# Expanding the convolution's filter rows inside the convolution stage, one group of four channels at a time

## The chip, the cores and the metric

One core of a Trainium2 chip runs the whole program. The metric is the device time of one execution in microseconds (us). Engines are called PE (TensorE matmul), PEld (TensorE weight load), DVE (VectorE), ACT (ScalarE), POOL (GpSimd) and SP (SyncE, which here only issues DMAs). Sixteen DMA engines serve the core. 1 KB is 1024 bytes in the rows of the DMA issues.

## The reference, cut to what matters

Two transformer-like layers work on x, of shape (32, 56, 56, 128). Layer 0 is windowed attention and a mixture of eight experts (top 2). Layer 1 is a focal modulation with three depthwise convolutions, and then a recurrent feed-forward part. The change touches the three convolutions of layer 1 and how their filters are prepared:

```
y = x @ Wf + bf                      # q (C), context (C), 4 gates
ctx = y[..., C:2*C]
for l in range(3):                   # kernels of 3x3, 5x5, 7x7, one per channel
    ctx = gelu(depthwise_conv_same(ctx, k[l]))
    total += ctx * gate[..., l:l+1]
total += gelu(mean over pixels of ctx) * gate[..., 3:]
```

## The kernel before

The program is a chain of six stages, each with its own buffers and semaphores: attention, experts, focal input, convolution, focal output, recurrent. A stage starts when the one before it has ended. Inside a stage each engine runs its own list of steps, and engines meet at semaphores. `hold(eng, sem, value, ticks)` is a wait on a semaphore.

**Filters.** A depthwise filter is run on PE as a product with a band matrix (a Toeplitz matrix). It is made in three moves. (1) In the expert stage the taps are put into a zeroed vector per channel, `gvec`, and stored once to DRAM as `gvec_dram` (128 channels). (2) `expand_taps` copies windows of that vector from DRAM to DRAM into `rows_dram`: for each channel 128 rows of `T_ALL` = 1152 numbers (256 + 384 + 512, for the three filter sizes, k = 0, 1, 2), each row shifted by one. Before, `rows_dram` holds all 128 channels. One call issues one DMA for `BATCH` = 16 channels, one k and one quarter (32 rows): access patterns of 16 x 32 rows x 256, 384 or 512 numbers. There are 8 x 3 x 4 = 96 such DMAs (`EXPANDS`), and SP issues one in each of the expert stage's steps 4 to 99 of 112 (`taps`, L664 to L675), ahead of that step's load. (3) In the convolution stage `load_taps_of(k, n)` (L1412) loads the rows of two channels into the SBUF tile `toep[k]` (128 partitions).

**Expert stage** (L572, N = 112 steps of 896 pixels). In step n SP does, in this order: `taps`, then the load of `xin` for step n + 3 (when DVE has freed its buffer, that is at about the start of step n), then it waits for the results of step n and stores them. DVE reads the `xin` of step n + 3 for its layer statistics (L817) late in step n, between its products for step n; its list is in order, so a late load stops DVE there. SP's list is unrolled (`straight_steps`).

**Convolution stage** (L1354). N = 64 steps of two channels; NG = 32 groups of `QUAD` = 4 channels, so a group lasts two steps, an even and an odd one. PE works three steps deep: in step n it does the first filter of channels n (`first_filter(n, 0)`, then `first_filter(n, 1)` for the two halves of the images), the second filter of n - 1 and the third of n - 2. Pictures come in by group: `load_pictures(g, half)` loads four channels for half of the images into `cin`, of which there is one buffer. Since the odd step needs channels 2 and 3 of it while the next group is being loaded, ACT copies them into `later` (`keep_later`, L1532, 64 copies in all), and the load of group g + 1 is asked for in the even step of group g, when the first filter has read channels 0 and 1 and `later` is made.

SP's list in step n is: (even n) the two picture loads; `load_taps_of(0, n + 2)`; (even n) four stores of a finished group from `out` to `ctx_all`, each of 28 partitions; when the third filter of step n - 2 is done, `load_taps_of(2, n)`; when the second filter of step n - 1 is done, `load_taps_of(1, n + 1)`. All these DMAs, like the expansion, go out on the one queue that SP issues on (q1).

Of the kernel before, what the change touches and what calls it, by code (L numbers as in the profile page):

```python
# [22 lines left out]
P = 128  # L23
# [62 lines left out]
def straight_steps(count, unroll, step):  # L86

    for n in range(count):
        step(Step(0, unroll, n), n, n - count)
# [41 lines left out]
def dram(ap, offset, dims):  # L134

    return bass.AP(ap.tensor, offset, [list(d) for d in dims])
# [435 lines left out]
def expert_stage(nc, B, x1, router_w, router_b, expert_w, expert_b, erank, ident, x2, kernels, gvec_dram, rows_dram):  # L572
# [18 lines left out]
    with S.ctx:  # L591
# [59 lines left out]
        def _(sp):  # L651
# [12 lines left out]
            def taps(first, last):  # L664

                if first == 1:
                    sp.wait_ge(taps_zero, 1)
                    load_taps(sp, gvec, kernels, taps_in)
                if first == 2:
                    sp.wait_ge(taps_in, 16 * sum(TAPS))  # L670
                    sp.dma_start(gvec_dram, gvec[:]).then_inc(gvec_out, 16)
                if first == 4:
                    sp.wait_ge(gvec_out, 16)
                if 4 <= first < 4 + EXPANDS:
                    expand_taps(sp, gvec_dram, rows_dram, first - 4, rows_made)  # L675

# [12 lines left out]

            straight_steps(N, U, step)  # L690
            for s in range(4):
                sp.wait_ge(x2_out[s], 16 * ((N + 3 - s) // 4))
            sp.wait_ge(rows_made, 16 * EXPANDS)

# [644 lines left out]
OWN = IMG // 2  # L1339
BATCH = 16  # L1340
EXPANDS = C // BATCH * len(TAPS) * 4


def expand_taps(eng, gvec_dram, rows_dram, part, sem):

    batch, k, quad = part // 4 // len(TAPS), part // 4 % len(TAPS), part % 4
    first, wide = quad // 2 * FROM + quad % 2 * ROW, P * BLOCKS[k]
    eng.dma_start(dram(rows_dram, (batch * BATCH * P + quad * SEG) * T_ALL + T_OFF[k],
                       [(P * T_ALL, BATCH), (T_ALL, SEG), (1, wide)]),
                  dram(gvec_dram, batch * BATCH * G_ALL + G_OFF[k] + P - 1 - first,  # L1350
                       [(G_ALL, BATCH), (-1, SEG), (1, wide)])).then_inc(sem, 16)


def convolution_stage(nc, B, c0, gates, gap_mask, ctx_all, gvec_dram, rows_dram):  # L1354
# [8 lines left out]
    with S.ctx:  # L1363
# [4 lines left out]
        cin = S.sb("cin", [P, B, PER, EVEN])  # L1368
        later = S.sb("later", [P, B, 2, EVEN])
        c1 = S.sb("c1", [P, 2, 2, B, EVEN])  # L1370
# [14 lines left out]
        zeroed, gates_in = S.sem("zeroed"), S.sem("gates_in")  # L1385
        c0_in, later_out = S.sems("c0_in", 2), S.sems("later_out", 2)
        toep_in = [S.sems(f"toep{k}_in", 2) for k in range(3)]
# [17 lines left out]
        def _(sp):  # L1405
# [6 lines left out]
            def load_taps_of(k, n):  # L1412

                at = 2 * n * P * T_ALL + T_OFF[k]
                sp.dma_start(toep[k][:, n % 2, :, :], dram(rows_dram, at, [(T_ALL, P), (P * T_ALL, 2), (1, P * BLOCKS[k])]))\
                  .then_inc(toep_in[k][n % 2], 16)
# [4 lines left out]
            for n, k in ((1, 0), (0, 1), (1, 1), (0, 2), (1, 2)):  # L1421
                load_taps_of(k, n)

            for n in range(N + 3):
                if n < N:
                    for half in range(2):
                        if n % 2 == 0 and n + 2 < N:
                            hold(sp, first_made[half], n + 1, ticks)
                            hold(sp, later_out[half], n // 2 + 1, ticks)
                            load_pictures(n // 2 + 1, half)  # L1430
                    if n + 2 < N:
                        hold(sp, first_made[1], n + 1, ticks)
                        load_taps_of(0, n + 2)
# [43 lines left out]
        def _(act):  # L1477
# [53 lines left out]

            def keep_later(n, half):  # L1532

                hold(act, c0_in[half], 16 * (n // 2 + 1), ticks)
                act.activation(later[:, images(half), :, :].rearrange("p b c i -> p b (c i)"),
                               cin[:, images(half), 2:4, :].rearrange("p b c i -> p b (c i)"), ACT.Copy).then_inc(later_out[half], 1)

            for n in range(N + 3):
# [8 lines left out]
                if 0 <= n - 1 < N:  # L1547
                    second_gelu(n - 1, 0)
                if n < N and n % 2 == 0:
                    keep_later(n, 0)  # L1550
                    keep_later(n, 1)
                if 0 <= n - 2 < N:
# [64 lines left out]
        def _(pe):  # L1617
# [39 lines left out]
            def first_filter(n, half, first):  # L1657
                if n.slot(2):
                    hold(pe, later_out[half], n.turn(2, 1, 1), ticks)
                else:  # L1660
                    hold(pe, c0_in[half], n.turn(2, 16, 16), ticks)
                if half == 0:
# [3 lines left out]
                else:  # L1666
                    hold(pe, first_out[0], n.val(1, 1), ticks)
                tiles = [(cin, later)[n.slot(2)][:, images(half), ch, :] for ch in range(2)]
                within(0, n, half, [p1[:, ch, :] for ch in range(2)], tiles,
# [840 lines left out]
def metaformer_program(nc, B, a):  # L2510
# [11 lines left out]
    gram = scratch("gram", C, C + 1)  # L2522
    taps = scratch("gvec_dram", C, G_ALL), scratch("rows_dram", C, P, T_ALL)
    attention_stage(nc, B, a["x_windows"], a["w_qkv_t"], a["w_proj_t"], a["b_proj"], a["rpb_rev"],
# [79 lines left out]
```

## Time and profile before

| | us |
|---|---|
| median of three runs | 8317.11 |
| the three runs | 8313.68, 8317.71, 8317.11 |
| the profiled execution: its own time | 8313.68 |
| its span, first to last instruction | 8311.7 |

The profile is of one execution. In it the expert stage lies from about 1850 to 3725 us, the focal input stage to 4323, the convolution stage to 5545, the focal output stage to about 6450, the recurrent stage to the end. Over the span PE is busy 92%, DVE 74%, POOL 72%, ACT 59%. DMA share is the mean busy share of the 16 DMA engines; as packets of one engine can overlap, it goes somewhat above 1.

### The profile page before, as it was taken

How to read it: one execution, taken by the hardware profiler on the slowest of the kernel's cores; microseconds unless marked ns; L12 is line 12 of the kernel's file. 1: busy time of each engine (PE TensorE's matmuls, PEld its weight loads, DVE VectorE, ACT ScalarE, POOL GpSimd, SP SyncE). 2: the span in 40 equal slices, each digit the busy share in tenths (PEclk: the TensorE clock that was granted, in tenths of full speed). 3: DMA queues.
4: the chain of work that ended last, by engine and by line, in shares of the span. 5: the costliest groups of instructions: out<-in, count | busy, mean ns of one | idle time of the engine just before them, and what ended most of it. 6: DMA issues, size and time to landing. Idle time of an engine off the chain costs nothing. (4 is left out here: it accounts for less than half of the span.)

```text
span 8311.7 us, 429190 instructions
## 1 busy us (share of the span) xinstructions
PE 7679.7 (92%) x164847; PEld 4671.6 (56%) x164847; DVE 6156.1 (74%) x20999; ACT 4874.3 (59%) x15781; POOL 5978.8 (72%) x7343
## 2 busy tenths in 40 slices
PE   7999999979999999988979999979999799999999
PEld 6777777764444444436753333327777555555555
DVE  7999999979999999988856777758888322222222
ACT  5666666655556565558975555536666444444444
POOL 8988888868888888878966666647777444444444
PEclk9999999989999999999989999989999899999999
DMA  1222222222333333317885555558888122222222
GB/s 52 58 57 59 58 58 57 59 58 79 103 105 109 102 106 109 101 59 247 305 267 149 157 165 163 164 136 227 236 227 223 53 58 58 58 58 58 58 58 53
DMA packets 836452, 948.56 MB, mean 114 GB/s; under 512 B 329994, under 2 KB 701067, under 8 KB 812812
## 3 DMA queue, kind: packets, MB, share of 16 engines
q1 hardware_dynamic: 835404, 942.12, 39.7%
q14 instruction: 383, 3.14, 0.1%
q10 hardware_dynamic: 576, 1.84, 0.1%
q8 instruction: 89, 1.46, 0.1%
HBM read 574.02 MB, written 445.22 MB: 123 GB/s over the span
## 5 line engine op out<-in xcount | busy, mean ns | idle before, releaser
L988 PE MATMUL moe_pe_out<-moe_we,moe_xnT 128*128 128x512 f32 x3136 | 1475.2, 605 | 150.4 <-DVE moe_acc L882 143.4
L2343 ACT ACTIVATE rec_yT<-rec_ph 128x16 f32<-128x16 f32 x6272 | 869.8, 183 | 946.7 <-PE rec_ph L2476 942.3
L784 ACT ACTIVATE moe_scaled<-moe_pe_out,moe_gate 128x128 f32<-128x128 f32 x3136 | 891.9, 367 | 653.7 <-PE moe_pe_out L988 651.7
L2476 PEld LDWEIGHTS rec_ph<-rec_yT,rec_vt 128*32 128x32 f32 x50160 | 793.8, 108 | 688.4 <-ACT rec_yT L2343 582.1
L2476 PE MATMUL rec_ph<-rec_yT,rec_vt 128*32 128x16 f32 x50160 | 1088.7, 192 | 17.8 <-issue 7.5
L988 PEld LDWEIGHTS moe_pe_out<-moe_we,moe_xnT 128*128 128x128 f32 x3136 | 544.6, 190 | 910.5 <-issue 909.1
L2390 DVE COPY rec_xT<-rec_pin 128x512 f32<-128x512 f32 x196 | 135.6, 692 | 1212.1 <-PE rec_pin L2437 1212.1
L1633 PE MATMUL conv_p<-conv_c,conv_toep 32*32 32x432 f32 (+3 forms) x20480 | 960.9, 532 | 9.2 <-DVE conv_out L1598 4.7
L307 POOL TENSOR_SCALAR att_xn<-att_xin,att_mv,att_rstd 128x128 f32<-128x128 f32 x1024 | 882.0, 871 | 54.1 <-POOL att_rstd L303 54.1
L722 POOL TENSOR_TENSOR moe_paired<-moe_scaled 128x256 f32<-128x256 f32 x784 | 582.7, 743 | 164.1 <-ACT moe_scaled L784 138.3
L2318 POOL TENSOR_SCALAR rec_xn<-rec_xin,rec_mv,rec_rstd 128x127 f32<-128x127 f32 x784 | 634.1, 821 | 41.5 <-POOL rec_rstd L2315 41.5
L2313 POOL TENSOR_SCALAR rec_rstd<-rec_mv 128x4 f32<-128x4 f32 x196 | 45.7, 233 | 845.4 <-DVE rec_mv L2385 807.3
L1633 PEld LDWEIGHTS conv_p<-conv_c,conv_toep 32*32 32x32 f32 (+1 forms) x20480 | 310.1, 105 | 609.8 <-issue 604.2
L1472 POOL TENSOR_TENSOR conv_g<-conv_c,conv_gate 128x448 f32<-128x448 f32 x256 | 330.6, 1311 | 435.7 <-ACT conv_c L1515 435.7
L715 POOL TENSOR_SCALAR moe_xn<-moe_xin,moe_mv,moe_rstd 128x127 f32<-128x127 f32 x560 | 483.9, 864 | 0.4 <-POOL moe_rstd L709 0.4
L1954 ACT ACTIVATE mod_z<-mod_xin,mod_nmean,mod_rstd_x 112x128 f32<-112x128 f32 x896 | 368.8, 483 | 171.3 <-DVE mod_nmean L2060 171.0
L330 ACT ACTIVATE att_prT<-att_pb 128x512 f32<-128x512 f32 x512 | 287.7, 597 | 233.6 <-PE att_pb L519 233.6
L1464 POOL TENSOR_TENSOR conv_g<-conv_c,conv_gate 128x448 f32<-128x448 f32 x256 | 394.2, 1570 | 27.0 <-ACT conv_c L1496 27.0
L312 POOL TENSOR_TENSOR att_xin<-att_xin,att_bproj 128x512 f32<-128x512 f32 x256 | 389.2, 1520 | 21.4
L730 POOL TENSOR_TENSOR moe_others<-moe_paired 128x128 f32<-128x128 f32 x784 | 360.4, 460 | 21.9 <-DVE moe_acc L927 4.2
L540 PE MATMUL att_pb<-att_wproj,att_oT 128*128 128x128 f32 x2048 | 297.7, 289 | 72.9 <-ACT att_oT L330 72.9
L1568 DVE TENSOR_REDUCE conv_pooled<-conv_c 128x32 f32<-128x896 f32 x128 | 139.0, 1086 | 286.2 <-ACT conv_c L1496 286.2
(213 smaller groups left out, 19726.1 us busy)
## 6 DMA issues: line engine op xcount, KB each, us to landing
c<-foc_cs SPq DMA_DIRECT2D x128, 448.0 KB, 7.9
conv_cin<-c SPq DMA_DIRECT2D x64, 896.0 KB, 7.3
att_xin<-x_windows SPq DMA_DIRECT2D x512, 98.0 KB
moe_xin<-x SPq DMA_DIRECT2D x112, 448.0 KB, 6.3
x<-moe_acc SPq DMA_DIRECT2D x112, 448.0 KB, 2.8
foc_xin<-x SPq DMA_DIRECT2D x32, 1568.0 KB, 8.5
q<-foc_qs SPq DMA_DIRECT2D x32, 1568.0 KB, 8.4
ctx_all<-conv_out SPq DMA_DIRECT2D x128, 392.0 KB
```

What stands on the lines that cost most here:

```text
L307: ins = pool.tensor_scalar(xn[:, a, t, :], xin[:, s, t, :], mv[:, a, t, 0:1], rstd[:, a, t:t + 1], ALU.subtract, ALU.mult)
L312: pool.tensor_tensor(xin[:, s, :, :], xin[:, s, :, :], bproj[:].unsqueeze(1).to_broadcast([P, PAIRS, C]), ALU.add).then_inc(bproj_added, 1)
L715: pool.tensor_scalar(xn[:, a, t, 0:C - 1], xin[:, n.slot(4), t, 0:C - 1], mv[:, a, t, 0:1], rstd[:, a, t:t + 1], ALU.subtract, ALU.mult).t ...
L722: pool.tensor_tensor(paired[:, b, :, :], scaled[:, b, 0:2, :], scaled[:, b, 2:4, :], ALU.add)\
L784: ins = act.activation(scaled[:, b, e, :], pe_out[:, b, 1, e * C:(e + 1) * C], ACT.Identity, scale=g)
L988: pe.matmul(pe_out[:, b, half, :], xnT[:, n.slot(2), t, :], we[:, half * 4:half * 4 + 4, :].rearrange("d e c -> d (e c)"), start=True, sto ...
L1464: ins = pool.tensor_tensor(g1[:, s, ch, images(half), :], c1[:, s, ch, images(half), :], gate[:, 0, images(half), :], ALU.mult)
L1633: return pe.matmul(bank[quad(to_half, to_row), 0:WIDE].rearrange("p (b i) -> p b i", i=EVEN)[:, :, i0:i1], toep[k][rows, n.slot(2), ch, at ...
L1954: ins = act.activation(z[:, b, t, 0:C], xin[:, m.slot(2), GRP * c + t, :], ACT.Identity, bias=nmean[:, b, t:t + 1], scale=rstd_x[:, b, t:t ...
L2318: ins = pool.tensor_scalar(xn[:, a, t, 0:C - 1], xin[:, n.slot(4), t, 0:C - 1], mv[:, a, t, 0:1], rstd[:, a, t:t + 1], ALU.subtract, ALU.mult)
L2343: act.activation(yT[:, a, column(t, half)], ph[:, a, half, sums(t)], ACT.Sigmoid).then_inc(moved[half], 1)
L2476: ins = pe.matmul(ph[r:r + 32, n.slot(2), half, sums(t)], vt[:, r:r + 32], before, start=False, stop=True, skip_group_check=True)
```

## The change

- `rows_dram` shrinks from 128 channels to three slots of four channels (`ROW_SLOTS` = 3, `QUAD` = 4).
- `expand_taps(eng, ..., group, sem)` now issues the whole expansion of one group of four channels: 12 DMAs (three k, four quarters), each with access patterns of 4 x 32 rows x 256, 384 or 512 numbers.
- The expert stage issues groups 0 and 1 alone, in its steps 107 and 108 (`last` of -5 and -4), ahead of the load of that step. Its SP list becomes a loop (`run_steps`).
- The convolution stage issues group 2 before its steps, and group n/2 + 2 at the start of each even step n from 2 to 58, once the last row load of the slot's earlier group has landed (`hold(sp, toep_in[2][...])`). `load_taps_of(0, ...)` waits on the slot's `rows_made`.
- `later` and the ACT copies go. `first_filter` reads all four channels from `cin`, and the pictures of group g + 1 are asked for in the odd step of group g, each half when `first_filter` of that half is done.

```diff
--- before.py
+++ after.py
@@ -669,10 +669,9 @@
                 if first == 2:
                     sp.wait_ge(taps_in, 16 * sum(TAPS))
                     sp.dma_start(gvec_dram, gvec[:]).then_inc(gvec_out, 16)
-                if first == 4:
+                if last in (-5, -4):
                     sp.wait_ge(gvec_out, 16)
-                if 4 <= first < 4 + EXPANDS:
-                    expand_taps(sp, gvec_dram, rows_dram, first - 4, rows_made)
+                    expand_taps(sp, gvec_dram, rows_dram, last + 5, rows_made)
 
             def step(n, first, last):
                 taps(first, last)
@@ -687,10 +686,10 @@
                 sp.dma_start(dram(x2, n.val(GROUP * C), [(T * C, P), (1, T * C)]), acc[:, n.slot(4), :, :])\
                   .then_inc(x2_out[n.slot(4)], 16)
 
-            straight_steps(N, U, step)
+            run_steps(sp, N, U, step, 5)
             for s in range(4):
                 sp.wait_ge(x2_out[s], 16 * ((N + 3 - s) // 4))
-            sp.wait_ge(rows_made, 16 * EXPANDS)
+            sp.wait_ge(rows_made, 2 * EXPANDS)
 
         @block.gpsimd
         def _(pool):
@@ -1337,18 +1336,20 @@
 SEG = 32
 FROM = IMG - SEG
 OWN = IMG // 2
-BATCH = 16
-EXPANDS = C // BATCH * len(TAPS) * 4
-
-
-def expand_taps(eng, gvec_dram, rows_dram, part, sem):
-
-    batch, k, quad = part // 4 // len(TAPS), part // 4 % len(TAPS), part % 4
-    first, wide = quad // 2 * FROM + quad % 2 * ROW, P * BLOCKS[k]
-    eng.dma_start(dram(rows_dram, (batch * BATCH * P + quad * SEG) * T_ALL + T_OFF[k],
-                       [(P * T_ALL, BATCH), (T_ALL, SEG), (1, wide)]),
-                  dram(gvec_dram, batch * BATCH * G_ALL + G_OFF[k] + P - 1 - first,
-                       [(G_ALL, BATCH), (-1, SEG), (1, wide)])).then_inc(sem, 16)
+ROW_SLOTS = 3
+EXPANDS = 16 * 4 * len(TAPS)
+
+
+def expand_taps(eng, gvec_dram, rows_dram, group, sem):
+
+    s = group % ROW_SLOTS
+    for k, blocks in enumerate(BLOCKS):
+        for quad in range(4):
+            first = quad // 2 * FROM + quad % 2 * ROW
+            eng.dma_start(dram(rows_dram, (s * QUAD * P + quad * SEG) * T_ALL + T_OFF[k],
+                               [(P * T_ALL, QUAD), (T_ALL, SEG), (1, P * blocks)]),
+                          dram(gvec_dram, group * QUAD * G_ALL + G_OFF[k] + P - 1 - first,
+                               [(G_ALL, QUAD), (-1, SEG), (1, P * blocks)])).then_inc(sem, 16)
 
 
 def convolution_stage(nc, B, c0, gates, gap_mask, ctx_all, gvec_dram, rows_dram):
@@ -1366,7 +1367,6 @@
         gate = S.sb("gate", [P, 4, B, EVEN])
         toep = [S.sb(f"toep{k}", [P, 2, 2, P * blocks]) for k, blocks in enumerate(BLOCKS)]
         cin = S.sb("cin", [P, B, PER, EVEN])
-        later = S.sb("later", [P, B, 2, EVEN])
         c1 = S.sb("c1", [P, 2, 2, B, EVEN])
         c2 = S.sb("c2", [P, 2, 2, B, EVEN])
         c3 = S.sb("c3", [P, 2, B, EVEN])
@@ -1383,7 +1383,8 @@
 
         ticks = S.sem("ticks")
         zeroed, gates_in = S.sem("zeroed"), S.sem("gates_in")
-        c0_in, later_out = S.sems("c0_in", 2), S.sems("later_out", 2)
+        rows_made = S.sems("rows_made", ROW_SLOTS)
+        c0_in = S.sems("c0_in", 2)
         toep_in = [S.sems(f"toep{k}_in", 2) for k in range(3)]
         first_made, second_part, second_made, third_made = (S.sems(k, 2) for k in ("first_made", "second_part", "second_made", "third_made"))
         first_out, second_out, third_out = (S.sems(k, 2) for k in ("first_out", "second_out", "third_out"))
@@ -1411,7 +1412,10 @@
 
             def load_taps_of(k, n):
 
-                at = 2 * n * P * T_ALL + T_OFF[k]
+                g = n // 2
+                if k == 0 and g >= 2:
+                    hold(sp, rows_made[g % ROW_SLOTS], EXPANDS * ((g - 2) // ROW_SLOTS + 1), ticks)
+                at = (g % ROW_SLOTS * PER + n % 2 * 2) * P * T_ALL + T_OFF[k]
                 sp.dma_start(toep[k][:, n % 2, :, :], dram(rows_dram, at, [(T_ALL, P), (P * T_ALL, 2), (1, P * BLOCKS[k])]))\
                   .then_inc(toep_in[k][n % 2], 16)
 
@@ -1420,13 +1424,17 @@
             load_pictures(0, 1)
             for n, k in ((1, 0), (0, 1), (1, 1), (0, 2), (1, 2)):
                 load_taps_of(k, n)
+            expand_taps(sp, gvec_dram, rows_dram, 2, rows_made[2])
 
             for n in range(N + 3):
+                g = n // 2 + 2
+                if n >= 2 and n % 2 == 0 and g < NG:
+                    hold(sp, toep_in[2][(n - 1) % 2], 16 * (n // 2), ticks)
+                    expand_taps(sp, gvec_dram, rows_dram, g, rows_made[g % ROW_SLOTS])
                 if n < N:
                     for half in range(2):
-                        if n % 2 == 0 and n + 2 < N:
+                        if n % 2 and n + 1 < N:
                             hold(sp, first_made[half], n + 1, ticks)
-                            hold(sp, later_out[half], n // 2 + 1, ticks)
                             load_pictures(n // 2 + 1, half)
                     if n + 2 < N:
                         hold(sp, first_made[1], n + 1, ticks)
@@ -1529,12 +1537,6 @@
                     hold(act, gated4[1], n, ticks)
                 act.activation(glob[:].rearrange("p c b -> p (c b)"), pm, ACT.Gelu, scale=1.0 / PIX).then_inc(glob_ready, 1)
 
-            def keep_later(n, half):
-
-                hold(act, c0_in[half], 16 * (n // 2 + 1), ticks)
-                act.activation(later[:, images(half), :, :].rearrange("p b c i -> p b (c i)"),
-                               cin[:, images(half), 2:4, :].rearrange("p b c i -> p b (c i)"), ACT.Copy).then_inc(later_out[half], 1)
-
             for n in range(N + 3):
                 if 0 <= n - 2 < N:
                     second_gelu(n - 2, 1)
@@ -1546,9 +1548,6 @@
                     first_gelu(n, 1)
                 if 0 <= n - 1 < N:
                     second_gelu(n - 1, 0)
-                if n < N and n % 2 == 0:
-                    keep_later(n, 0)
-                    keep_later(n, 1)
                 if 0 <= n - 2 < N:
                     third_gelu(n - 2, 0)
                     third_gelu(n - 2, 1)
@@ -1655,17 +1654,14 @@
                 return ins
 
             def first_filter(n, half, first):
-                if n.slot(2):
-                    hold(pe, later_out[half], n.turn(2, 1, 1), ticks)
-                else:
-                    hold(pe, c0_in[half], n.turn(2, 16, 16), ticks)
+                hold(pe, c0_in[half], n.turn(2, 16, 16), ticks)
                 if half == 0:
                     hold(pe, toep_in[0][n.slot(2)], n.turn(2, 16, 16), ticks)
                     if first >= 1:
                         hold(pe, first_out[1], n.val(), ticks)
                 else:
                     hold(pe, first_out[0], n.val(1, 1), ticks)
-                tiles = [(cin, later)[n.slot(2)][:, images(half), ch, :] for ch in range(2)]
+                tiles = [cin[:, images(half), n.slot(2) * 2 + ch, :] for ch in range(2)]
                 within(0, n, half, [p1[:, ch, :] for ch in range(2)], tiles,
                        (((BOTH, 0), (BOTH, 0)), ((HIGH, -1), (LOW, 1)))).then_inc(first_made[half], 1)
 
@@ -2520,7 +2516,7 @@
     gates = scratch("gates", P, 4, B, EVEN)
     ctx_all = scratch("ctx_all", GROUPS, P, B, QUAD, EVEN)
     gram = scratch("gram", C, C + 1)
-    taps = scratch("gvec_dram", C, G_ALL), scratch("rows_dram", C, P, T_ALL)
+    taps = scratch("gvec_dram", C, G_ALL), scratch("rows_dram", ROW_SLOTS, QUAD, P, T_ALL)
     attention_stage(nc, B, a["x_windows"], a["w_qkv_t"], a["w_proj_t"], a["b_proj"], a["rpb_rev"],
                     a["shift_mask"], a["ident"], x1)
     expert_stage(nc, B, x1, a["router_w"], a["router_b"], a["expert_w"], a["expert_b"], a["erank"], a["ident"], x2,
```

## Rows read from the trace of the kernel before

**Rows 1.** Stretches: PE, PEld, DVE, ACT, POOL busy (instructions), PE clock, DMA share, GB/s

```profile
1953.00:3516.00 1563.00, 1434.49 (x4665) 693.62 (x4665) 1532.36 (x6847) 934.45 (x3231) 1346.51 (x1997) 1.00 0.34 104
3516.00:3725.00 209.00, 186.21 (x585) 88.19 (x583) 200.50 (x869) 122.12 (x424) 169.27 (x255) 0.99 0.17 58
...
4323.00:5545.00 1222.00, 1159.46 (x24704) 383.86 (x24704) 853.81 (x768) 679.12 (x1153) 721.75 (x522) 0.97 0.56 154
```

**Rows 2.** Waits of PE, 4450 to 5450: total us, times, longest

```profile
PE conv_p L1633 <- ACT conv_c L1515: 0.2, 1, 0.2
```

**Rows 3.** PE, order of time: start us, us; first filter's halves, two groups

```profile
4873.36 1.84 PE L1633 MATMUL conv_p<-conv_cin,conv_toep 64*32 64x448 f32 x32
4878.01 1.50 PE L1633 MATMUL conv_p<-conv_cin,conv_toep 64*32 64x448 f32 x24
...
4909.23 1.84 PE L1633 MATMUL conv_p<-conv_cin,conv_toep 64*32 64x448 f32 x32
```

**Rows 4.** SP's DMA issues of the same two steps, in order of time

```profile
4871.94 2.15 SPq L1415 DMA_DIRECT2D conv_toep<-rows_dram  x2
4884.07 1.85 SPq L1408 DMA_DIRECT2D conv_cin<-c  x2
...
4889.37 4.81 SPq L1440 DMA_DIRECT2D ctx_all<-conv_out  x4
```

**Rows 5.** DMA issues of the page: count, KB each, median us from issue to landing

```profile
conv_cin<-c SPq DMA_DIRECT2D x64, 896.0 KB, 7.3
...
x<-moe_acc SPq DMA_DIRECT2D x112, 448.0 KB, 2.8
...
ctx_all<-conv_out SPq DMA_DIRECT2D x128, 392.0 KB
...
rows_dram<-gvec_dram SPq DMA_DIRECT2D x32, 1024.0 KB, 6.6
conv_toep<-rows_dram SPq DMA_DIRECT2D x64, 512.0 KB, 6.3
...
rows_dram<-gvec_dram SPq DMA_DIRECT2D x32, 512.0 KB, 5.5
```

**Rows 6.** SP at the kernel's start: 14 loads of 49 partitions each

```profile
26.36 7.75 SPq L260 DMA_DIRECT2D att_xin<-x_windows  x14
```

**Rows 7.** Stretches of 1 us while these loads run (columns as rows 1)

```profile
30.00:31.00 1.00, 0.00 (x0) 0.00 (x0) 0.96 (x6) 0.00 (x0) 0.00 (x0) 1.00 0.48 144
...
34.00:35.00 1.00, 0.00 (x0) 0.00 (x0) 0.29 (x4) 0.00 (x0) 1.00 (x2) 1.00 0.50 149
```

**Rows 8.** Stretches of 0.5 us during one expansion of 16 channels

```profile
3467.50:3468.00 0.50, 0.50 (x2) 0.19 (x1) 0.50 (x3) 0.15 (x1) 0.26 (x2) 1.00 0.95 360
3468.00:3468.50 0.50, 0.50 (x3) 0.23 (x2) 0.50 (x3) 0.27 (x2) 0.50 (x1) 1.00 0.95 332
```

**Rows 9.** Stretches of 2 us in the convolution stage

```profile
4881.00:4883.00 2.00, 2.00 (x56) 0.76 (x44) 2.00 (x3) 1.82 (x4) 2.00 (x3) 1.00 0.00 0
4887.00:4889.00 2.00, 2.00 (x61) 0.68 (x56) 1.92 (x2) 0.05 (x1) 0.00 (x0) 1.00 1.16 301
4891.00:4893.00 2.00, 2.00 (x48) 0.43 (x32) 1.51 (x3) 1.87 (x4) 0.00 (x0) 1.00 1.17 336
```

**Rows 10.** SP near the expert stage's end (order of time)

```profile
3596.09 0.34 SPq L687 DMA_DIRECT2D x<-moe_acc  x1
3596.54 0.37 SPq L661 DMA_DIRECT2D moe_xin<-x  x1
...
3645.57 0.34 SPq L687 DMA_DIRECT2D x<-moe_acc  x1
```

**Rows 11.** DVE: the statistics that need the load issued at 3596.54

```profile
3607.74 0.86 DVE L817 BATCH_NORM_STATS2 moe_stat<-moe_xin 128x6 f32<-128x128 f32 x4
```

**Rows 12.** The first copies into later on ACT, and PE behind them

```profile
4352.34 1.79 ACT L1535 ACTIVATE conv_later<-conv_cin 128x896 f32<-128x896 f32 x2
...
4353.74 2.65 PE L1633 MATMUL conv_p<-conv_later,conv_toep 64*32 64x448 f32 x24 [3.54 <-ACT conv_later L1535]
```

## The prediction, made before the changed kernel was run

> **What bounds the kernel now.** I first read the table of stretches, to see what each touched stage runs into. In the expert stage DVE is busy 1532 of 1563 us, and the DMA engines are at 0.34 while the expansion runs and 0.17 without it [rows 1]. In the convolution stage PE is busy 1159 of 1222 us, ACT 679, and the DMA share is 0.56 [rows 1]. Then the waits of PE: in 1000 us of this stage it waits 0.2 us in all [rows 2]. So the stage is PE's own work: the first filter of one even step starts at 4873.36 and of the next at 4909.23 [rows 3], a pair of steps (a group) takes 35.87 us, and nothing but fewer or faster matmuls would shorten it. Work taken off ACT or the DMA queue gains nothing there; work put on the queue costs only once it is late. So the change is judged by what the 16 DMA engines can do in 35.87 us, and by how late a picture load may land.
>
> **Removed.** (a) The 96 expansions in the expert stage. Its DMA share halves, but DVE sets its pace, and SP, which issues them, spends most of a step waiting for results: nothing. If DMA traffic did slow DVE, the steps with and without expansions would differ; but the products per us (4665 in 1563 us, 585 in 209 us [rows 1]) are no more in the second. (b) The 64 copies on ACT, 0.9 us each (two in 1.79 us [rows 12]). They hide behind PE, except the first, for which PE waited: the copy began at 4352.34, after the first gelus, and PE started at 4353.74 [rows 12]; it now starts some 1.3 us earlier. (c) SP's list in the expert stage as a loop: SP is never what is waited for; nothing.
>
> **Moved: the pictures.** They were asked for in the even step, at 4884.07 [rows 4], 10.7 us after that step's first filter began, and needed at 4909.23: 25 us of room for a landing of 7.3 us [rows 5]. Now half 0 is asked for in the odd step, when its first filter (some 2 us) is done: 17.93 + 2.2 = 20.1 us after the even step began. It is needed at 35.87, so the room is 15.7 us (half 1 the same, both ends 4.6 us later). Against a landing of 7.3 us this is free, unless the queue is 8 us or more behind when the load is asked for. There is one buffer, so PE must then wait; it waits at once, with no slack of its own [rows 2].
>
> **Added: the expansion in the stage.** Each group writes 4 x 128 x 1152 x 4 bytes = 2.36 MB, and its DMAs go into SP's one queue ahead of everything else of the pair. How fast is it? The issue's shape matters. The 14 loads of 49 partitions at the kernel's start were issued back to back within 7.75 us [rows 6], so there was always more queued; yet the engines' share stood at 0.48 to 0.50 and the rate at 144 to 149 GB/s [rows 7]. An expansion of 16 channels runs at 0.95 and 332 to 360 GB/s [rows 8]. The ratio 148/346 is 0.43, which is 7/16. So a DMA with 49 rows outermost ran on 7 engines at 21 GB/s each, the same 7 for all fourteen, and one with 16 or 128 on all 16: it is cut into equal parts along its outermost dimension. The new expansion has 4 channels outermost, so I take 4 engines, the same 4 for all 12 DMAs.
>
> A page of the Trainium skill says this as a rule: in "DMA: Bandwidth & Descriptors", section "Why a DMA increments its semaphore by 16 and not by 1", the number of engines is the largest one up to 16 that divides the slowest dimension of both access patterns, and on this kind of queue it is the lowest-numbered ones. The trace agrees (49 gives 7, and 148 GB/s). By that rule the new DMAs get 4 engines and the time is the forecast below.
>
> The rows by themselves would also bear another reading, that 7 is what any shape gets that 16 does not divide; it is a rival below.
>
> *One group's expansion* on 4 engines: 2.36 MB at 4 x 21.3 GB/s (mean of rows 7 and 8 per engine) = 27.7 us. Bounds: landing medians of 6.6 us for 1024 KB and 5.5 us for 512 KB [rows 5] give 512 KB in 1.1 us, 30 GB/s per engine, so 20 us. From above, the share: 0.34 - 0.17 [rows 1] of a 16.4 us step (3596.09 to 3645.57 is three steps [rows 10], 16.5 us each) is 2.8 us per old DMA, three of which hold a group's bytes: 8.4 us on 16 engines, 33.5 us on 4. I take 27.7, since rows 7 and 8 agree on it, for small and large rows.
>
> *The pair's other DMAs* on the same engines: pictures 2 x 896 KB, stores 4 x 392 KB [rows 5], filter rows 2 x (256 + 384 + 512) KB: 5664 KB = 5.80 MB, at 301 to 336 GB/s [rows 9] 17.3 to 19.3 us; the share says 0.56 x 35.87 = 20.1 us. I take 19.5.
>
> *A gap*: an expansion waits for the landing of the pair's last rows of k = 2. A store of 448 KB lands in 2.8 us [rows 5], of which some 1.4 are data, so completion plus a new start cost 1.4 us, with the 0.5 us of an issue 1.9; one more row load (1 us) runs meanwhile: 1 us, at most 2.
>
> Sum: 27.7 + 19.5 + 1 = 48.2 us on engines that have 35.87: **12.3 us per pair too much**. It goes like this. The expansion starts a few us into the even step. Row loads, stores and the pictures asked for at 20 us stand behind it on four engines, and a load has landed only when its last engine is done. The pictures of the next group land after 27.7 us + stores and rows (about 9) + 3.4 + 1, some 41 us after the expansion's start. PE stops at every even step. The row loads of the next steps stand ahead of the pictures in the queue, so they add nothing; SP, held back by the full queue, is late only with what stands behind the same four engines. Twelve engines idle meanwhile.
>
> Pairs: groups 3 to 31 are expanded in the loop, group 2 ahead of it. The 28 pairs from step 4 to 59 have stores too: 28 x 12.3 = 344 us. The first two pairs: group 2's expansion begins when the initial loads are in (about 4346) and ends near 4374; pictures asked for at 4356 and 4361 land near 4380, where step 2 would begin near 4369: 11 us. The next pair has no stores (5 us less): 7 us. The last two pairs have no expansion: nothing. Stage: **+362 us**.
>
> **Added: two groups at the expert stage's end.** In steps 107 and 108, 12 DMAs stand between the last store and the load for three steps on. In the trace that load is issued at the step's start (3596.54 [rows 10]) and DVE reads it at 3607.74 [rows 11]: 11.2 us of room. Step 107 begins with the store at 3645.57 [rows 10]. Store data 1.4, expansion 27.7, load data 1.4, with starts and completion some 1.4: landing near 3677.5, needed at 3657.2. DVE's list is in order and DVE bounds the stage, so it loses 20 us, and again in step 108: **+40 us** (bounds 25 and 52).
>
> **Sum.** 362 + 40 - 1.3 = +401 us on the profiled execution's 8313.68 (span 8311.7, 2 us around it): 8715 us. The median of the runs is 3.4 us above it, so 8715 to 8718: I say **8716 us**.
>
> **Rivals.**
> - *Hidden after all (not slower).* If the 12 DMAs spread over all 16 engines (or over different fours), an expansion takes 27.7/4 = 7 us, 8.4 by the share. Then 8.4 + 20.1 = 28.5 us of 35.87 are used, the queue is all but empty when the pictures are asked for at 20 us, and both stages stay as they are: 8312 us, the first copy's 1.3 us gained. It decides where expansion plus the rest fits in 35.87: 16 us, that is 7 engines or more. For it: the cut is seen for loads into SBUF alone, and no row shows a DMA from DRAM to DRAM with few rows outermost. Against it: rows 7. 0.10.
> - *Seven engines for this shape too.* 27.7 x 4/7 = 15.8 us, and 15.8 + 19.5 + 1 = 36.3: 0.4 x 28 = 12 us, and 2 x 8 in the expert stage: 8341 us. For it: rows 7 show 7 and nothing smaller. Against it: equal parts of 4 rows can't go to 7 engines. 0.03.
> - *Late on all 16 engines.* Spread, but each of the 12 DMAs pays its own 5.5 to 6.6 us [rows 5] because short DMAs do not overlap: 12 x 6 = 72 us per group, so some 92 us per pair and +1600 us. The 14 loads of rows 7, 10 us for all, overlap well: 0.02.
> - *Expansion at its fast bound.* 20 + 17.3 + 1 = 38.3 us: 2.4 x 28 = 68, start 6, expert stage 25: +98, 8412 us. Four engines may run faster when the others leave DRAM alone. Part of the forecast's case.
> - *At its slow bound.* 33.5 + 20.1 + 2 = 55.6: 19.7 x 28 = 552, start 35, expert 52: +638, 8950 us. Also part of it.
> - *Faster.* Only if the lighter DMA traffic helps the expert stage while the convolution hides its own: I see no wait that it would shorten. 0.02, within the hidden case's neighbourhood but apart from it.
>
> **How the numbers follow.** The four-engine case has 0.83, hidden 0.10, seven engines 0.03, faster 0.02, far slower 0.02. The range is the four-engine case between its bounds, 8412 to 8950, with a little above for stalls between reads and writes of DRAM: 8410 to 9000, which I expect to hold the time 8 times in 10. Slower by over 0.2% (about what a measurement of this kernel tells from no change): 0.88; within: 0.10; faster: 0.02.
>
> **What would show it.** Right: PE waiting for the picture load at nearly every even step, 12 us each; pairs of some 48 us; a DMA share near 4/16 while an expansion runs, and 85 GB/s; DVE idle about 20 us twice near 3660 and 3700, for `moe_xin`; the other stages unchanged. Wrong: a pair still at 35.87 us (the four-engine step failed); waits for filter rows (`conv_toep`) instead (the place of the wait failed); a stall of another size (the rate per engine, or the work counted beside it). PE's clock might drop in the gaps; as PE then has 12 us to spare per pair, I cost that at nothing.

## The result and the profile after

The changed kernel takes 8618.3 us (median; 8610.47 to 8620.64), the kernel before, run beside it, 8317.41 us (8313.68 to 8319.57). The ratio is 1.0363, 95% interval 1.0348 to 1.0378: slower by 301 us. I had forecast 8716 us, slower by 401.

The profiled execution of the changed kernel took 8630.57 us, 12 us above the median; its span is 8628.6 us against 8311.7, so 316.9 us are to be found in the trace. First the table of stretches of the changed kernel: the expert stage before any of its expansions, the convolution stage whole, and two short stretches in which an expansion runs. The columns after the instruction counts are PE's clock, the DMA share and GB/s, as in [rows 1].

```profile
1950.00:3520.00 1570.00, 1439.07 (x4674) 694.20 (x4674) 1539.65 (x6867) 939.37 (x3242) 1352.60 (x2004) 1.00 0.17 56
...
3668.00:3670.00 2.00, 0.00 (x0) 0.00 (x0) 0.00 (x0) 1.11 (x4) 0.00 (x0) 1.00 0.27 101
4830.00:4838.00 8.00, 8.00 (x192) 2.60 (x175) 4.51 (x5) 4.02 (x7) 1.49 (x2) 1.00 0.27 100
...
4369.00:5859.00 1490.00, 1206.81 (x24704) 385.92 (x24704) 837.49 (x768) 626.04 (x1089) 670.93 (x522) 0.90 0.59 174
```

The reader is to see three things. The expert stage without the expansion does 4674 products in 1570 us, 2.98 per us, as it did with the expansion (4665 in 1563 [rows 1]): taking the traffic away gained nothing. The convolution stage is 1490 us long instead of 1222. And while an expansion runs, the share is 0.27 and the rate 100 GB/s, where an expansion of 16 channels had 0.95 and 332 to 360 [rows 8]: a share of 4/16 would be 0.25, so I read this as four of the sixteen engines at work, at 25 GB/s each.

Next the waits of PE in the changed kernel's convolution stage (4400 to 5900 us), and the starts of three even steps, in order of time:

```profile
PE conv_p L1632 <- DMA conv_cin<-c: 221.4, 29, 9.3
```

```profile
4818.06 2.65 PE L1632 MATMUL conv_p<-conv_cin,conv_toep 64*32 64x448 f32 x24 [7.61 <-DMA conv_cin<-c]
...
4863.23 2.65 PE L1632 MATMUL conv_p<-conv_cin,conv_toep 64*32 64x448 f32 x24 [7.91 <-DMA conv_cin<-c]
...
4908.57 2.65 PE L1632 MATMUL conv_p<-conv_cin,conv_toep 64*32 64x448 f32 x24 [8.29 <-DMA conv_cin<-c]
```

PE waited 0.2 us in all before [rows 2]. Now it waits at 29 even steps for the pictures, and a pair takes 45.2 us against 35.87 [rows 3]. From the even step that starts at 4457.58 to the one that starts at 5723.17 there are 28 pairs: 1265.6 us, 45.2 each. The wait is 7.6 us of the difference of 9.3; the other 1.7 us are PE's own work gone slower. The first 24 matmuls after the wait take 2.65 us, where 32 took 1.84 [rows 3]. The clock shows why, in three stretches around the wait that ends at 4863.23:

```profile
4855.00:4857.00 2.00, 0.32 (x8) 0.00 (x0) 1.50 (x3) 1.69 (x4) 0.01 (x1) 1.00 0.98 269
4860.00:4862.00 2.00, 0.00 (x0) 0.00 (x0) 0.00 (x0) 0.00 (x0) 2.00 (x2) 0.50 0.95 244
4866.00:4868.00 2.00, 2.00 (x56) 0.49 (x32) 0.00 (x0) 1.21 (x2) 0.00 (x0) 0.98 0.53 194
```

The granted clock is still 1.00 (2.4 GHz) as PE stops, 0.50 (1.2 GHz) later in the wait and when PE restarts, and 0.98 in the stretch from 4866 on.

SP's list over one pair of the changed kernel (compare [rows 4]):

```profile
4822.74 14.77 SPq L1349 DMA_DIRECT2D rows_dram<-gvec_dram  x12
4837.70 3.60 SPq L1419 DMA_DIRECT2D conv_toep<-rows_dram  x1
4841.41 4.57 SPq L1448 DMA_DIRECT2D ctx_all<-conv_out  x4
4846.10 4.51 SPq L1419 DMA_DIRECT2D conv_toep<-rows_dram  x2
4850.72 8.79 SPq L1409 DMA_DIRECT2D conv_cin<-c  x2
4859.70 3.83 SPq L1419 DMA_DIRECT2D conv_toep<-rows_dram  x3
4868.04 14.82 SPq L1349 DMA_DIRECT2D rows_dram<-gvec_dram  x12
```

SP is never idle for long: twelve issues take 14.8 us. I read this as an issue that stands until the queue has room, a queue that empties at the speed of four engines: four issues of the same shape took 2.6 us where only a store stood ahead of them (e6 below), and 24 issues of half the size took 41.9 us on two engines (e4). Everything follows in a chain to the next expansion, with one hole: from 4863.5 to 4868.04 SP waits for a landing. In that hole the DMA engines run nearly empty:

```profile
4867.00:4870.00 3.00, 2.85 (x58) 1.00 (x50) 0.85 (x1) 1.89 (x4) 0.00 (x0) 1.00 0.11 36
```

SP's own waits, summed over the stage:

```profile
SPq L99 <- DMA conv_toep<-rows_dram: 120.2, 28, 4.5
```

Last, the end of the expert stage: SP's issues in steps 106 and 107, and the DVE instruction that needs the load.

```profile
3653.45 0.34 SPq L686 DMA_DIRECT2D x<-moe_acc  x1
3653.84 16.20 SPq L1349 DMA_DIRECT2D rows_dram<-gvec_dram  x12
3670.17 2.41 SPq L661 DMA_DIRECT2D moe_xin<-x  x1
```

```profile
3681.97 0.87 DVE L816 BATCH_NORM_STATS2 moe_stat<-moe_xin 128x6 f32<-128x128 f32 x4 [16.91 <-DMA moe_xin<-x]
```

The load went out 0.45 us behind the store before [rows 10]; now it goes out 16.7 us behind it, and DVE waits 16.9 us (29.7 in the two steps).

**Where the 316.9 us are.** The convolution stage, from its first row load to the next stage's first load, took 1222.7 us and takes 1489.5: +266.8. The end of the expert stage, from the store at 3645.57 [rows 10] (now 3653.45) to the first load of the next stage (3731.9, now 3777.3): +37.5. The store itself lies 7.9 us later in this execution, in a part of the kernel where nothing was slowed, and 4.7 us are in the other stages: together 12.6 us, and this execution is 12 us above the median.

### The profile page after: what moved, and what is told of

It reads as the page before. It is cut to its first block and busy times, and to the rows that moved or that the text cites. A ratio compares the mean times of both kernels' runs of the same rounds, so it can differ in the third digit from the quotient of the medians.

```text
span 8628.6 us, 429974 instructions
## 1 busy us (share of the span) xinstructions
PE 7741.5 (90%) x164847; PEld 4678.1 (54%) x164847; DVE 6145.5 (71%) x20999; ACT 4826.5 (56%) x15717; POOL 5930.4 (69%) x7343
## 3 DMA queue, kind: packets, MB, share of 16 engines
q1 hardware_dynamic: 835404, 942.12, 37.5%
q10 hardware_dynamic: 576, 1.84, 0.1%
## 5 line engine op out<-in xcount | busy, mean ns | idle before, releaser
L1632 PE MATMUL conv_p<-conv_c,conv_toep 32*32 32x432 f32 (+3 forms) x20480 | 988.4, 544 | 9.0 <-DVE conv_out L1597 4.7
L1480 POOL TENSOR_TENSOR conv_g<-conv_c,conv_gate 128x448 f32<-128x448 f32 x256 | 330.0, 1308 | 754.5 <-ACT conv_c L1523 754.5
L1632 PE MATMUL conv_p<-conv_cin,conv_toep 64*32 64x448 f32 (+1 forms) x4096 | 284.6, 634 | 258.7 <-DMA conv_cin<-c 243.2
L1586 DVE TENSOR_TENSOR conv_g<-conv_gate,conv_glob 128x896 f32<-128x896 f32 x128 | 160.6, 1254 | 341.6 <-ACT conv_glob L1538 341.6
```

Of the source, the lines that this page charges most:

```text
L1632: return pe.matmul(bank[quad(to_half, to_row), 0:WIDE].rearrange("p (b i) -> p b i", i=EVEN)[:, :, i0:i1], toep[k][rows, n.slot(2), ch, at ...
```

## The experiments

All edits are against the changed kernel unless said. Ratios are of the kernel against the kernel before.

**e1 to e4: how many channels one DMA holds.** The same 2.36 MB per pair of steps, issued at the head of each of the 24 even steps from 0 to 46, as 3, 6, 12 or 24 DMAs. All 128 channels are kept in DRAM, the first 32 expanded early in the expert stage, so no slot has to come free.

```diff
-                if n >= 2 and n % 2 == 0 and g < NG:
-                    hold(sp, toep_in[2][(n - 1) % 2], 16 * (n // 2), ticks)
-                    expand_taps(sp, gvec_dram, rows_dram, g, rows_made[g % ROW_SLOTS])
+                if n % 2 == 0 and n // 2 + 8 < NG:
+                    for part in range(n // 2 * PER_PAIR, (n // 2 + 1) * PER_PAIR):   # PER_PAIR = 48 // CH
+                        expand_part(sp, gvec_dram, rows_dram, 32 // CH * 12 + part, CH, rows_made[n // 8 % 2])
...
-                               [(P * T_ALL, QUAD), (T_ALL, SEG), (1, P * blocks)]),
+                       [(P * T_ALL, ch), (T_ALL, SEG), (1, wide)]),
```

Expected, CH = 16, 8, 4, 2 in turn:

> The changed kernel with the same bytes expanded in the convolution stage at the same pace (4 channels' worth ahead of each even step, pairs 0 to 23), but in 3 DMAs with 16 channels outermost instead of 12 with 4; all 128 channels are kept in DRAM, and the first 32 are expanded in steps 4 to 27 of the expert stage. My theory (a DMA runs on as many engines as its outermost size lets it be cut into, 4 here): an expansion takes 24/4 = 6 us of all engines, 6 + 20 fits in 35.87, PE waits for no picture, pairs stay at 35.87 us, time 8312 to 8318 us. Rival, the traffic itself or the late picture load costs the time whatever the shape: pairs stay near 45 us, 24 of them, 8530 us or more.

> As e1, with 6 DMAs of 8 channels per pair. My theory: 8 engines, 2.36 MB at 200 GB/s = 11.8 us, with 20 of other work 31.8 us, below 35.87: no wait, 8312 to 8320 us. Rival, any outermost size below 16 is slow alike: as with 4 channels, near 8500 us.

> As e1, with 12 DMAs of 4 channels per pair (4 engines). No slot has to be free, so the expansion waits for no landing. My theory: 23.6 us (2.36 MB at the 100 GB/s seen in the changed kernel) + 19.6 us of other work on the same 4 engines = 43.2 us per pair, 7.3 too much, 24 pairs: +176, near 8490 us. If the 45.3 us of the changed kernel has nothing to do with the gap at that wait: 9.4 x 24 = 226, near 8540 us. Rival of e1 as there: 8530 us too, so e1 and e2 beside this one decide.

> As e1, with 24 DMAs of 2 channels per pair. My theory: 2 engines, 50 GB/s, 47.2 us + 19.6 = 66.8 us per pair, 31 too much, 24 pairs: +742, near 9055 us. Rival, the cost comes from the number of DMAs and SP's issue time (0.34 to 0.54 us each): 12 more per pair give 5 us more than e3, near 8600 us.

Measured:

| outermost size | DMAs per pair | us, median | ratio (95%) | pair, us, mean |
|---|---|---|---|---|
| 16 (e1) | 3 | 8321.2 | 0.9985 (0.9966 to 1.0004) | 35.88 |
| 8 (e2) | 6 | 8320.2 | 0.9996 (0.9970 to 1.0021) | 35.88 |
| 4 (e3) | 12 | 8456.0 | 1.0149 (1.0105 to 1.0193) | 41.8 |
| 2 (e4) | 24 | 8996.5 | 1.0797 (1.0751 to 1.0844) | 64.1 |

(The kernel before had a median of 8321.9 in these runs. Pairs are read from the starts of the first filter in even steps; for e3 and e4 they are the mean of the 22 pairs from step 4 to step 48.) The waits of PE in the convolution stage of e3 and then e4, which include some 22 us of the stage's start:

```profile
PE conv_p L1629 <- DMA conv_cin<-c: 127.4, 24, 22.3
```

```profile
PE conv_p L1629 <- DMA conv_cin<-c: 654.1, 25, 28.8
```

And a stretch inside an expansion of e1, of e2 and of e4:

```profile
4811.00:4812.00 1.00, 1.00 (x19) 0.30 (x2) 0.25 (x1) 0.50 (x1) 1.00 (x2) 1.00 0.97 342
```

```profile
4806.00:4809.00 3.00, 3.00 (x66) 1.05 (x66) 1.81 (x2) 0.64 (x3) 3.00 (x3) 1.00 0.54 200
```

```profile
4805.00:4815.00 10.00, 10.00 (x224) 3.26 (x210) 8.58 (x8) 5.48 (x11) 9.24 (x7) 1.00 0.13 50
```

Sixteen channels outermost give 0.97 and 342 GB/s, eight 0.54 and 200, four 0.27 and 100, two 0.13 and 50: the number of engines is the number of channels, up to 25 GB/s each. The cost has a threshold, as the sum says: 11.8 us on 8 engines fit into a pair beside the rest, 23.6 on 4 don't. The rival that the traffic, the late pictures or the place in the queue cost the time falls with e1 and e2, which have all three. The rival of the issue time falls with e4: 12 more DMAs per pair cost 22 us per pair, not 5. e3 and e4 came out 34 and 59 us below what I expected, by 1.4 and 2.4 us per pair: the other DMAs of a pair are less than the 19.6 us I put down, see below.

One rival is left by the four times alone: as the bytes are the same, fewer channels also mean more DMAs, and a fixed 2 us for each DMA would give the same 12, 24 and 47 us for e2, e3 and e4. The trace of the changed kernel settles it. Its twelve DMAs go out as four of 128 KB, four of 192 KB and four of 256 KB, and at 2 us each their rates would be some 65, 100 and 130 GB/s. By the bytes moved, these stretches lie in the first, the second and the third four:

```profile
4826.00:4829.00 3.00, 3.00 (x73) 1.27 (x80) 2.97 (x4) 2.78 (x5) 0.00 (x0) 1.00 0.27 95
4831.00:4837.00 6.00, 6.00 (x144) 2.18 (x136) 4.01 (x4) 3.03 (x5) 0.49 (x1) 1.00 0.27 100
4839.00:4842.00 3.00, 3.00 (x58) 1.05 (x65) 1.97 (x2) 1.89 (x3) 2.97 (x3) 1.00 0.26 95
```

The rate is the same for all three sizes, so the time goes with the bytes and not with the number of DMAs.

**e5: the pictures alone.** Against the kernel before.

```diff
-                        if n % 2 == 0 and n + 2 < N:
+                        if n % 2 and n + 1 < N:
                             hold(sp, first_made[half], n + 1, ticks)
-                            hold(sp, later_out[half], n // 2 + 1, ticks)
                             load_pictures(n // 2 + 1, half)
...
-                    keep_later(n, 0)
-                    keep_later(n, 1)
```

> The kernel before with one part of the change alone: the pictures are asked for in the odd step, and the copies on ACT are gone; the expansion stays in the expert stage. My theory: 15.7 us of room for a landing of 7 us, PE waits for no picture: 8312 to 8318 us, the start of the second step 1.3 us earlier. Rival, the later picture load costs something by itself: a wait for conv_cin at even steps, 1 us or more each, 8350 us or more.

8318.3 us, ratio 1.0005 (0.9987 to 1.0023). The later load and the 64 copies fewer make no difference that can be measured. The 1.3 us at the start are too few to see in these times.

**e6: four engines in the expert stage alone.** The kernel before, each DMA of 16 channels cut into four of 4.

```diff
-                    expand_taps(sp, gvec_dram, rows_dram, first - 4, rows_made)
+                    for four in range(4):
+                        expand_taps(sp, gvec_dram, rows_dram, first - 4, four, rows_made)
...
-                       [(P * T_ALL, BATCH), (T_ALL, SEG), (1, wide)]),
+                       [(P * T_ALL, 4), (T_ALL, SEG), (1, wide)]),
```

> The kernel before with each expansion of 16 channels cut into four DMAs of 4 channels, all in the expert stage as before. My theory: 4 engines, 100 GB/s; a step's 512, 768 or 1024 KB take 5.2, 7.9 or 10.5 us ahead of the load that DVE reads 11.2 us after its usual issue. With 1.4 us of store, 1.4 of load and 1.4 of start and completion the load lands after 9.4, 12.1 and 14.7 us, needed after 11.7: DVE waits 0.4 and 3 us in 32 steps each: +110 us, near 8430 us (bounds 8350 and 8480). Rival, four engines matter only in the convolution stage's crowded queue: 8317 us.

8524.3 us, ratio 1.0237 (1.0188 to 1.0286): +204 us, nearly twice the +110 and above my upper bound. It is the median of two runs, 8501.6 and 8546.9; the profiled one is the second, +227 us. The waits of DVE in the expert stage:

```profile
DVE moe_stat L818 <- DMA moe_xin<-x: 138.6, 61, 5.5
DVE moe_odd L881 <- PE moe_pe_out L989: 75.5, 54, 3.0
```

The first line is the mechanism: 139 us in 61 waits, where I had expected waits in 64 steps. The second was 7.4 us before and is the part that I had left out. PE's clock over these steps is 0.95:

```profile
2000.00:3500.00 1500.00, 1314.15 (x4011) 634.19 (x4010) 1306.86 (x5891) 804.47 (x2781) 1161.29 (x1718) 0.95 0.28 93
```

When DVE stops, PE soon has nothing to do; the trace shows its clock at 1.00 in the stretch 1953 to 3516 before [rows 1]. PE's work is slower too: 4669 products from 1960 to 3700 keep it busy for 1524.5 us, where 4665 took 1434.5 [rows 1]. That the slower products after each stop make the 75 us is argued from these rows, and not tested by itself.

**e7: groups 0 and 1 early and spread.**

```diff
-                if last in (-5, -4):
+                if first == 4:
                     sp.wait_ge(gvec_out, 16)
-                    expand_taps(sp, gvec_dram, rows_dram, last + 5, rows_made)
+                if 4 <= first < 28:
+                    expand_taps(sp, gvec_dram, rows_dram, (first - 4) // 12, rows_made, [(first - 4) % 12])
```

> The changed kernel with the 24 DMAs of groups 0 and 1 issued one per step in steps 4 to 27 of the expert stage (SP's list there unrolled again) instead of 12 each in steps 107 and 108. A DMA of 4 channels takes 1.3 to 2.6 us on 4 engines, the load behind it has 11.2 us. My theory: the two waits of DVE for moe_xin (29.7 us in all in the changed kernel's trace) go, 8618 - 30 = 8588 us. Rival, that stall is made up by slack elsewhere: 8615 us or more.

8586.7 us (ratio 1.0326, 1.0289 to 1.0363), 31.7 below the changed kernel; the wait for `moe_xin` is gone from DVE's list, the waits of PE for pictures stay (238.7 us with the start). So the expert stage's end was 32 us of the 301.

**e8: four slots.** The expansion waits for rows loaded two steps earlier.

```diff
-ROW_SLOTS = 3
+ROW_SLOTS = 4
...
-                    hold(sp, toep_in[2][(n - 1) % 2], 16 * (n // 2), ticks)
+                    if n >= 4:
+                        hold(sp, toep_in[2][1], 16 * (n // 2 - 1), ticks)
```

> The changed kernel with four slots of rows instead of three, so the expansion at an even step waits for rows loaded two steps earlier and is issued at once. My theory: the wait of SP for the landing of the newest rows (120.2 us in 28 waits) is a gap in which the four engines run dry but for one row load; without it a pair takes the sum of the work, 43.2 instead of 45.3 us: 2 x 28 = -56 us, near 8560 us. Rival, the pair is held by SP's own issues, which block on the full queue and not on this wait: 8615 us.

8528.1 us (ratio 1.0238, 1.0208 to 1.0267), 90 below the changed kernel. SP's list of e8, order of time:

```profile
4830.36 16.59 SPq L1349 DMA_DIRECT2D rows_dram<-gvec_dram  x12
...
4867.75 3.93 SPq L1419 DMA_DIRECT2D conv_toep<-rows_dram  x3
4871.78 5.57 SPq L1349 DMA_DIRECT2D rows_dram<-gvec_dram  x5
```

From one expansion to the next 41.4 us, with no hole in front of the second. Over the stage the 28 pairs from step 4 (4451.32) to step 60 (5623.03) take 41.8 us each, so the gap was worth 3.4 us per pair (45.2 - 41.8). I had put it at 1 in the prediction and at 2 here, which is why 8560 us was too high.

**e9: the expansion behind the pictures.** e8's kernel with the expansion in the odd step.

```diff
+                g = n // 2 + 3
+                if n % 2 and g < NG:
+                    if n >= 3:
+                        hold(sp, toep_in[2][1], 16 * (n // 2), ticks)
+                    expand_taps(sp, gvec_dram, rows_dram, g, rows_made[g % ROW_SLOTS])
```

> The kernel of e8 (four slots) with the expansion moved from the head of the even step to the odd step, right behind the two picture loads. My theory: the four engines have about 42 us of work per pair of 35.87 wherever the expansion stands, so the pair stays near 42 us and PE now waits for filter rows (conv_toep) or, a pair later, for the pictures all the same: 8520 to 8540 us. Rival: what costs is only that the pictures stand behind the expansion; ahead of it they land in time and the rows have enough room: pairs near 36 to 37 us, 8370 us or less.

8542.4 us (ratio 1.0274, 1.0257 to 1.0291), 2 us above the range that I gave and far from the rival's 8370. PE's waits in the stage:

```profile
PE conv_p L1634 <- DMA conv_toep<-rows_dram: 134.3, 32, 7.7
PE conv_p L1634 <- DMA conv_cin<-c: 30.3, 2, 22.2
```

The pictures are in time, and the wait has moved to the filter rows; a pair still takes 42.3 us (4814.12 to 4856.45; 42.0 in the mean of 28). What costs is the load on the four engines, and not the order.

**e10 and e11: is PE on the chain?** Extra products that write columns nothing reads; e11 has the same edit in the kernel before.

```diff
+                for _ in range(EXTRA):   # 4
+                    pe.matmul(p1[:, 0, WIDE:BANK], ones[:], ones[:, 0:BANK - WIDE], start=True, stop=True, skip_group_check=True)
                 tiles = ...
```

> The changed kernel with four more small products on PE (128x128 by 64 columns, into columns of p1 that nothing reads) ahead of each half of the first filter, 16 per pair, some 3 us per pair at full clock. My theory: a pair is set by SP's queue and the four engines alone, neither PE's work nor its half clock after a wait is on that chain: the waits shrink by 3 us, the pair stays at 45.3 us, 8618 us (8610 to 8630). Rival, the half clock and PE's own work are part of the pair: +3 us per pair, 8700 us or more.

> The kernel before with the same extra products, as the price of them where PE sets the pair: 16 x 0.2 us per pair, +3.2 x 32 = +100 us, near 8420 us (8380 to 8480).

e11: 8432.2 us (ratio 1.0139, 1.0118 to 1.0159), +115 us: a pair takes 39.5 us (4856.50 to 4896.02), 3.65 more. e10: 8636.8 us (ratio 1.0398, 1.0371 to 1.0424), 18.5 above the changed kernel, and PE's waits for pictures:

```profile
PE conv_p L1666 <- DMA conv_cin<-c: 128.3, 29, 21.6
```

They were 243 us with the start in the changed kernel; 115 us of work went into them, and the pairs stayed at 45.2 us. The 18.5 us put the run 7 us above the range that I gave, where the rival asked for 8700 or more. In the traces they lie in part at the stage's two ends, where the queue does not hold PE: the pair from step 2 is 4.4 us longer and the pair from step 60 4.7. So neither PE's work nor its half clock sets the pair in the changed kernel.

## Why the prediction was right or wrong, step by step

**What bounds the kernel.** Right: PE in the convolution stage, DVE in the expert stage. The removed parts gave nothing: the rate of the expert stage is the same without the expansions, and e5 shows that the copies and the moved pictures cost and give nothing.

**Four engines.** Right, and it decides everything. It was drawn from loads of 49 partitions that ran on 7 engines [rows 7], and e1 to e4 show it for 16, 8, 4 and 2. The rule of the Trainium skill ("DMA: Bandwidth & Descriptors", section "Why a DMA increments its semaphore by 16 and not by 1") is that the number of engines is the largest one up to 16 that divides the slowest dimension of both access patterns. The traces agree for DMAs from DRAM to DRAM at each of these sizes (a share of 0.97, 0.54, 0.27 and 0.13 at 16, 8, 4 and 2). The rivals "hidden" and "seven engines" fell in the changed kernel's own trace, at 0.27 and 100 GB/s.

**The sum per pair, 48.2 against 45.2 us.** The mechanism was right; three terms were mis-sized. Two were forecast too high and one too low:

| term | forecast, us | measured, us | from |
|---|---|---|---|
| expansion | 27.7 | 23.6 | 2.36 MB at 100 GB/s |
| other DMAs of the pair | 19.5 | 18.2 | e8's pair of 41.8 less 23.6 |
| gap | 1 | 3.4 | 45.2 less e8's 41.8 |

Only the first term is read by itself; the other two are differences between runs. The failed step of the first is "2.36 MB at 4 x 21.3 GB/s": I took the rate of an engine from rows in which 7 or 16 of them were at work, and four alone do 25 GB/s each. The landing times gave 30 as a bound, and the measured rate lay about half way. The second: 20.1 us from the share counts packets that overlap, and 19.3 from the bytes was at the lower of two rates. The difference is not the same in every run: e3 gives 41.8 - 23.6 = 18.2, e4 64.1 - 47.2 = 16.9; why is not shown. The third: I let the row load that flows during the wait fill it, but SP first waits for the landing, then issues, and the engines stand at a share of 0.11 from 4867 to 4870. Together -3.0 us per pair, over 28 pairs -83 us. That the sum came this near is in part luck: the gap, too low by 2.4 us, hid nearly half of the 5.4 us by which the other two terms were too high.

**The first two pairs.** Forecast 11 + 7, measured 4.9 + 1.5 (46.9 us from the stage's start to step 2 before, 51.8 now; then 36.8 for 35.3). SP issued the first expansion from 4377.55 to 4405.78, beginning some 9 us after the stage's start, and the share stands at 0.26 or 0.27 in the stretches of 2 us from 4404 to 4408: the expansion ended near 4408, 39 us after the start. I had let it begin 23 us and end 51 us after the start, behind the initial loads. -12 us. With 28 x 9.3 + 6.4 = 267 the stage's +266.8 is accounted for.

**The expert stage's end.** Forecast +40, of it 20 us of wait in each of two steps. The trace has 16.9 and 12.8, the stage 37.5 in all, and e7 puts the price at 31.7. Right in place and kind; the faster expansion takes 4 us off each wait. The 37.5 are 7.8 us more than the waits for the loads; DVE's waits for PE in this part went from 1.3 to 6.9 us, and PE's clock is 0.50 from 3673 to 3684. That the clock makes them is argued, not tested.

**PE's clock, costed at nothing.** Right for the convolution stage: it falls to 0.50 in the waits, as I said it might, costs about 1.7 us of PE's time per pair, and e10 shows that this is not on the chain. For the expert stage I had not asked the question; e6 shows what it can be worth there, where PE has no such slack.

**The sum.** 401 forecast, 301 measured: -83 for the pairs, -12 for the first two, -8 for the expert stage's end (40 against 32). That is -103 for a difference of -100; the parts come from single executions and the total from medians, and 3 us are not assigned.

## What to carry to other kernels

Before a DMA is cut into smaller ones, look at its outermost dimension: at sizes of 16, 8, 4 and 2 it set how many of the 16 engines worked here, and the DMA share and GB/s of a stretch in which it runs alone tell it at a glance (0.27 and 100 GB/s for four). Sum the work of the busiest engines over a period, not the mean share over all 16, which stood at 0.59 in a stage bound by DMA. A wait on a landing in front of a long transfer is a gap in the queue, and one slot more took it away (90 us here).

## What the runs showed of the hardware that I had not expected

- A DMA engine copied from DRAM to DRAM at 25 GB/s when 2, 4 or 8 of them did so (50, 100 and 200 GB/s), against 21 to 22.5 when all 16 did (332 to 360 GB/s [rows 8]).
- An issue on SP seems to stand while the queue is full: 12 issues of four channels took 14.8 us, where four of them took 2.6 us with only a store ahead (e6), and 24 issues of two channels took 41.9 us (e4).
- PE's clock fell to half within a wait of 8 us and was still there when PE restarted; at 28 of the 29 waits the first 24 products took 2.65 us.
- In e6's profiled execution, 139 us of DVE's waits for loads (2.3 us each) came with 68 us more of its waits for PE (75.5 against 7.4), with PE's clock at 0.95 in place of 1.00.
